# Norms of gathered rows split between VectorE and GpSimd, new orders around them, and rank matmuls moved behind a row tile

## The diff under test

On GpSimd `scales` made four instructions of each norm: variance plus epsilon, power -0.5, mean times scale, times -1. Now, for all gathered tiles but tile 0, VectorE makes variance plus epsilon (a new tile `vef`) and minus the mean behind its aggregation, and GpSimd the power and the product. `norm_rows`, `early_gelu` and `early_w2` stand in a new order in ScalarE's queue, and the statistics of tile 1 stand ahead of `early_w2(5)` in VectorE's. The two rank matmuls stand behind all four chunks of `x_att(b, 1)`, not ahead of the last.

```diff
 # GpSimd
+            def scales_rows(rs):
+                rr = slice(rs[0], rs[-1] + 1)
+                pool.wait_ge(varf_ok, 1 + 2 * rows_step(rs[0]))
+                pchain(pool.tensor_tensor(rsf[:, rr], vef[:, rr], half_neg[:, 0:len(rs)], ALU.pow))
+                pool.tensor_tensor(nmf[:, rr], nmf[:, rr], rsf[:, rr], ALU.mult).then_inc(nmf_ok, 1)
...
             for r in range(1, TB):
-                pool.wait_ge(varf_ok, r + 1)
-                scales(mvf[:, r:r + 1], rsf[:, r:r + 1], nmf[:, r:r + 1], nmf_ok)
+                scales_rows([r])
             for r in range(TB, RT):
                 gather(r)
             for r in range(TB, RT, 2):
-                pool.wait_ge(varf_ok, rows_step(r) + 1)
-                scales(mvf[:, r:r + 2], rsf[:, r:r + 2], nmf[:, r:r + 2], nmf_ok)
+                scales_rows([r, r + 1])
 # ScalarE
             early_evict(2)
             first_w1(0)
+            norm_rows(1)
             early_evict(3)
             early_gelu(2)
-            norm_rows(1)
-            early_gelu(3)
             early_w2(6)
             norm_rows(2)
+            early_gelu(3)
             take_xgT(1)
+            norm_rows(3)
             early_w2(7)
-            norm_rows(3)
             take_xgT(2)
             take_xgT(3)
 # VectorE, stats_rows
                 for r in rs:
                     ins = dve.bn_aggr(mvf[:, r, :], bnf[:, r, :])
-                ins.then_inc(varf_ok, 1)
+                if rs[0] == 0:
+                    ins.then_inc(varf_ok, 1)
+                    return
+                chain(ins)
+                rr = slice(rs[0], rs[-1] + 1)
+                dve.tensor_scalar(nmf[:, rr], mvf[:, rr, 0], -1.0, None, ALU.mult).then_inc(varf_ok, 1)
+                dve.tensor_scalar(vef[:, rr], mvf[:, rr, 1], EPS, None, ALU.add).then_inc(varf_ok, 1)
 # VectorE, the queue
             early_w2(4)
+            stats_rows([1])
             early_w2(5)
-            stats_rows([1])
             stats_rows([2])
 # TensorE
-            x_att(b, 1, range(1, HC - 1))
+            x_att(b, 1, range(1, HC))
             pe.wait_ge(su_ok, 1)
             pe.wait_ge(g4_ok, B)
             pe.matmul(rank_ps, ones[:, :], su[:, :], start=True, stop=False)
             pe.matmul(rank_ps, neg_below[:, :], ub[:, :], start=False, stop=True).then_inc(rank_done, 1)
-            x_att(b, 1, range(HC - 1, HC))
             x_att(b, 2)
```

More of the change, by code:

```diff
@@ L162, in build @@
         nmf = sb("nmf", [P, RT])
+        vef = sb("vef", [P, RT])
         xg = xrow[:, :, :, :].rearrange("p a t h -> p (a t) h")
```

## The computation

```python
def _layernorm(x, axis=-1, eps=1e-05):
    m = jnp.mean(x, axis=axis, keepdims=True)
    v = jnp.var(x, axis=axis, keepdims=True)
    return (x - m) / jnp.sqrt(v + eps)

# cross-attention on features f = ctx, values = layernorm(x)
query, key = f @ Wq.T + bq, f @ Wk.T + bk
attention = softmax(query @ key.T)
x = x + einsum('bln,bmn->blm', layernorm(x), attention)

# experts, on hidden = layernorm(x) as 2048 rows
logits = hidden @ router_w.T
top_p, top_i = top_k(softmax(logits), 2)
# position of each choice in its expert; kept if below the capacity of 128
h = gelu(buf @ w1.T + b1) @ w2.T + b2          # buf: the rows that were kept
x = x + sum over both choices of (kept ? h * top_p : 0)
```

## Where the time went without the edit

| | before |
|---|---|
| measured time, median of 3 (lowest to highest) | 289.46 us (288.54 to 289.83) |
| profiled execution: own time, span | 288.58 us, 286.8 us |
| granted TensorE clock, mean | 0.995 of full speed |
| busy share of the span | TensorE 96%, VectorE 66%, ScalarE 49%, GpSimd 28% |
| the chain of work that ended last, by engine | TensorE 80%, VectorE 7%, DMA 6%, ScalarE 4%, issue 1% |
| TensorE's busy tenths in 40 equal slices | 7899999999999997999999999999999999999992 |

### Profiler output for the unedited kernel

One profiled execution on the slowest core, in us unless ns is written; L12 is line 12 of the kernel. 1 busy time (PEld: TensorE's weight loads), 2 busy tenths in 40 slices (PEclk: granted clock), 3 DMA queues, 4 the chain that ended last, 5 costly groups with the idle time before them and its releaser, 6 DMA issues.

```text
span 286.8 us, 4016 instructions
## 1 busy us (share of the span) xinstructions
PE 274.3 (96%) x1340; PEld 219.3 (76%) x1340; DVE 188.2 (66%) x431; ACT 139.5 (49%) x252; POOL 80.8 (28%) x108
## 2 busy tenths in 40 slices
PE   7899999999999997999999999999999999999992
PEld 3666778678576875899988888888888888888871
DVE  3789989879879898777754554558753543543541
ACT  4666848738665179557635624324233233333300
POOL 3433494791750058235710000005000000000022
PEclk9999999999999999999999999999999999999997
DMA  6992798937761230400000000002100000000012
GB/s 205 362 378 84 240 367 312 355 145 232 257 221 75 111 110 14 135 22 1 8 2 0 2 0 0 0 0 107 42 0 1 0 0 0 0 0 0 0 39 110
DMA packets 14592, 28.23 MB, mean 98 GB/s; under 512 B 1320, under 2 KB 2088, under 8 KB 14576
## 3 DMA queue, kind: packets, MB, share of 16 engines
q1 hardware_dynamic: 13120, 24.02, 23.8%
q0 software_dynamic: 1456, 4.00, 4.6%
HBM read 21.59 MB, written 6.43 MB: 98 GB/s over the span
## 4 chain that ended last, share of the span: by engine, by line
PE 80%; DVE 7%; DMA 6%; ACT 4%; issue 1%; POOLq 0%; SPq 0%; ACTq 0%
PE E L1042 13%; PE E L1044 12%; PE E L1043 12%; PE X L1042 8%; PE X L1043 7%; PE X L1044 7%; PE P L1044 5%; PE P L1043 5%; PE P L1042 5%; DMA w_raw<-in_w2T 4%; PE P L1068 2%; DVE nmax L681 1%; DMA out<-xrow 1%; DMA wqk_raw<-in_wqkT 1%; DVE att L686 1%; PE X L1082 1%
## 5 line engine op out<-in xcount | busy, mean ns | idle before, releaser
L540 ACT ACTIVATE att<-E,b1c 128x512 f32<-128x512 f32 (+1 forms) x32 | 21.1, 661 | 53.4 <-PE E L1044 53.4
L403 POOL DMA_INDIRECT out<-xrow,id_put x8 | 8.5, 1066 | 130.7 <-DVE xrow L946 129.3
L476 ACT ACTIVATE w_hi<-w_raw 128x512 fp32r<-128x512 f32 (+1 forms) x40 | 25.1, 629 | 35.5 <-PE P L1044 35.1
L899 DVE TENSOR_TENSOR w_lo<-w_raw,w_hi 128x512 fp32r<-128x512 f32 x32 | 22.1, 689 | 14.5 <-ACT w_hi L476 14.4
L894 DVE TENSOR_TENSOR w_lo<-w_raw,w_hi 128x512 fp32r<-128x512 f32 x32 | 21.9, 686 | 4.6 <-ACT w_hi L473 4.3
L1042 PE MATMUL E<-xT_hi,w_hi 128*128 128x512 f32 x64 | 24.9, 389 | 0.0
L1043 PE MATMUL E<-xT_lo,w_hi 128*128 128x512 f32 x64 | 24.9, 389 | 0.0
L1044 PE MATMUL E<-xT_hi,w_lo 128*128 128x512 f32 x64 | 24.9, 389 | 0.0
L473 ACT ACTIVATE w_hi<-w_raw 128x512 fp32r<-128x512 f32 (+1 forms) x40 | 24.7, 622 | 0.0
L1042 PE MATMUL E<-attT_hi,w_hi 128*128 128x384 f32 (+1 forms) x64 | 23.5, 367 | 0.0
L909 DVE CAST q_hi<-att 128x512 fp32r<-128x512 f32 (+1 forms) x16 | 6.6, 410 | 25.4 <-ACT att L540 25.3
(11 more groups left out here) (274 smaller groups left out, 709.3 us busy)
## 6 DMA issues: line engine op xcount, KB each, us to landing
xT_raw<-in_xT SPq DMA_DIRECT2D x4, 1024.0 KB, 6.0
xrow<-in_x SPq DMA_DIRECT2D x4, 1024.0 KB, 8.6
w_raw<-in_w1T SPq DMA_DIRECT2D x4, 1024.0 KB, 8.6
w_raw<-in_w2T SPq DMA_DIRECT2D x4, 1024.0 KB, 11.2
out<-xrow SPq DMA_DIRECT2D x16, 256.0 KB, 4.3
ctx_raw<-in_ctxT SPq DMA_DIRECT2D x2, 512.0 KB, 8.9
ctx_raw<-in_ctxT SPq DMA_DIRECT2D x2, 256.0 KB, 3.3
hot<-in_ctxT SPq DMA_DIRECT2D x1, 512.0 KB, 4.5
```

Of the source, the lines that this page charges most:

```text
L403: pool.indirect_dma_start(out_rows[:, :], bass.IndirectOffsetOnAxis(ap=id_put[:, r:r + 1], axis=0), xg[:, r, :], None, bounds_check=N - 1, ...
L476: act.activation(w2_hi[:, slot], w2_raw[:, bass.ds(f, 1), :].rearrange("p a h -> p (a h)"), ACT.Copy).then_inc(done, 1)
L540: act.activation(g[:, slot, cols], h_ps[slot][:, cols], ACT.Gelu, bias=b1c[:, bass.ds(f, 1)]).then_inc(gelu_ok, 1)
L899: dve.tensor_tensor(w2_lo[:, slot], w2_raw[:, bass.ds(f, 1), :].rearrange("p a h -> p (a h)"), f32(w2_hi[:, slot]), ALU.subtract).then_inc ...
```

## Timing with the edit

About level: a run takes 0.34% less time than it did.

The kernel after takes 288.80 us (median of 20 runs) against 289.65 us (median of 20); the ratio is 0.9966 with a 95% interval of 0.9953 to 0.9978, which makes it 0.98 us faster (0.64 to 1.36 us). One of the 20 runs before took 1560.61 us and is not in the ratio, which is taken over fast runs alone. The profiled execution of after took 288.27 us with a span of 286.5 us. The gain is real and smaller than half a per cent.

What follows compares the result with a forecast made beforehand. TensorE, gapless after 115.09 us, was taken as the bound, so only that start could move. Rank move 0 or 0.1 us lost, norm and order waits mostly moving: 0.3 us gained in sum, 289.2 us forecast, range 288.1 to 290.1 us.

Steps and rivals of the forecast that it cites:

- What bounds the kernel: TensorE runs the feed-forward without gaps after 115.09 us; only its start can move, by at most 2.16 us.
- the sum: All terms up to the main feed-forward together: the waits move rather than go, and 0.3 us is gained.
- the rank move: Last attention batch: TensorE fills its 0.29 us wait, VectorE gets ranks about 0.4 us later; 0, or 0.1 us lost.
- No measurable change: Whole kernel: time within 0.5% of before, chance 0.83; faster by over 0.5% 0.11, slower 0.06.
- its slack: VectorE's 0.36 us of idle time ahead of its last attention row, claimed to be used up by later ranks.
- The norm: Row tile 1: statistics about 0.6 us earlier, two VectorE steps replace two on GpSimd; first norm about 1 us sooner.
- The orders: ScalarE's nearly full queue: fourth eviction and third Gelu about 0.7 us back, row tile 3's turn about 0.6 us forward.
- The slower end that was named: ScalarE stands at row tile 1 for a late gather, holding evictions, Gelus and TensorE about 2 us: 291.4 us; slower 0.06.

## Review

### Why the prediction was right on the outcome, and where its sum was off

The main cause: two of the three parts of the change each free about 0.4 us in the short stretch ahead of the main feed-forward, and the third, the new orders, gives nothing. With the rank matmuls moved alone, the stretch from the last batch's first attention product to the first index matmul (which makes the row numbers for the gathers) fell from 13.81 to 13.39 us. With the norm's arithmetic split alone, the stretch from there to the first main matmul fell from 16.17 to 15.82 us. With both and without the new orders the kernel took 0.9964 of the time before (0.9949 to 0.9980), with the whole change 0.9966 (0.9953 to 0.9978). Over all traces, the first stretch is 13.83 us with the old place of the ranks (mean of four) and 13.39 us with the new (mean of three); the second is 16.30 us with the old norms and orders (mean of 16.17 and 16.43 us) and 15.92 us with the new ones (mean of three). That makes 0.82 us, within the 0.64 to 1.36 us that the times show.

Point by point:

- **What bounds the kernel: right.** The prediction said that TensorE is full after 115.09 us and that only the start of that part can move. From the first main matmul to the end all eight traces take 171.7 to 171.8 us, and neither the kernel before nor the one after has a wait of TensorE listed there.
- **The outcome: right, the size not.** A change of less than half a per cent and a time of 289.2 us (288.1 to 290.1) were forecast; it came out at 288.80 us. But the sum said 0.3 us, and 0.98 us was measured. In the sum the norms and orders gave the 0.3 us and the rank move nothing. The first of these came out near its size, 0.25 us in the trace of after (0.38 us by the means above), though out of other parts: the split alone gave 0.35 us and the orders took 0.1 us back. What the sum missed is the rank move's 0.41 us; the rest up to 0.98 us is within the interval of the times and no trace resolves it. "No measurable change" did not hold either, as the interval of the ratio (0.9953 to 0.9978) lies clear of 1. That the time fell inside the range owes something to luck, as the range was 2 us wide.
- **The rank move: wrong step, 0 or 0.1 us lost forecast, 0.41 us gained.** It was assumed that VectorE gets the ranks 0.4 us later and uses up its slack. VectorE does not look for the ranks until it has finished an attention row of 0.73 us that stands ahead of them in its queue. In the kernel before, the rank matmuls were done 0.30 us before VectorE took up the ranks (91.17 and 91.47 us); moved, they end at 91.73 us, and VectorE's rank step starts at 91.82 us, right behind the row. So VectorE lost nothing, and TensorE got back 0.45 us, not 0.29: from the last product ahead of the rank matmuls (start 90.28 us) to the next product (91.03 us) it had taken 0.75 us, and in the kernel after 0.30 us (91.29 to 91.59 us). All of this lies ahead of the rank matmuls, which start 0.68 us after that product before and 0.23 us after it now; the wait is listed from the end of a record of 0.39 us, while products without a wait start 0.23 us apart, so 0.16 us of it is hidden. With the ranks one chunk later still, VectorE waited 0.58 us and the stretch grew from 13.40 to 14.06 us, so it is the row that covers the move, and it covers little more than the one chunk.
- **The norm: wrong step.** The first norm was to come about 1 us sooner, and came 0.69 us sooner (9.56 to 8.87 us after the index matmuls). ScalarE's queue was taken as nearly full, so that the waits would move rather than go. It looked full because its instructions overlap in the records (0.62 us long, but 0.52 us apart when nothing holds them back), and the waits were as small as that overlap. In the kernel before, the norms of tiles 1, 2 and 3 ended at 108.48, 110.27 and 112.11 us, and ScalarE used them at 108.52, 110.31 and 112.15 us: GpSimd's four steps a tile set the pace, three times. An estimate from these records: had ScalarE begun each norm 0.10 us before the end of the record ahead of it, as it does when nothing holds it, it would have begun them 0.16, 0.05 and 0.12 us sooner, 0.33 us in all. With the split alone GpSimd's part of the three norms fell from 1.51, 1.71 and 1.75 us to 0.87, 0.83 and 1.24 us, the norms end 0.26, 0.96 and 1.19 us ahead of their use, and the main part starts 0.35 us sooner.
- **The orders: forecast as moves that cancel, and that is nearly so.** The turn of tile 3 did come forward by the 0.6 us forecast (from 14.10 to 13.48 us after the first index matmul), but not by the orders alone: with the split alone it came at 13.74 us, with the orders alone at 14.09 us. The fourth eviction and the third Gelu went back, by 0.98 and 0.96 us instead of the 0.7 forecast. TensorE's waits of 0.72 and 1.15 us became waits of 0.56, 0.43 and 0.17 us. That is 0.71 us less, while the stretch is 0.25 us shorter: TensorE's recorded busy time in it rose from 13.69 to 14.14 us, as its records overlap only where nothing is waited for, so lists of waits cannot be subtracted from each other. Without the orders the stretch is 15.78 and 15.82 us in two traces, with them 15.88 to 15.96 us in three: they cost 0.1 us rather than give anything, and without the split 0.13 to 0.39 us (16.56 us against 16.43 and 16.17 us). By the time alone this 0.1 us cannot be told from nothing.
- **The slower end that was named** needed ScalarE to stand at row tile 1 for a late gather. It did stand there, 0.84 us, but for GpSimd's norm; in the kernel with the new orders and the old arithmetic that was 1.24 us, and the stretch 0.13 to 0.39 us longer. In no trace is a wait listed ahead of VectorE's statistics of tile 1, so the gather was not late and the 2 us forecast for that stay untested.

### What to carry to other kernels

Ahead of a move on one engine, look at what the consumer does at that moment: a result that comes later costs nothing as long as an earlier instruction of the consumer's queue covers it, and here one chunk more uncovered 0.58 us. When a queue looks full, compare the end of each producer with the start of its consumer: gaps of a constant 0.04 us over three tiles showed that GpSimd set the pace, although no idle time was listed. Putting an instruction that waits at the head of an in-order queue holds all that stands behind it, so a new order is tried by itself and kept only if the trace shows that it gives something.

### What the runs showed of the hardware

GpSimd's small steps take longer while VectorE subtracts two tiles of SBUF. The power of one column took 0.58 us beside VectorE's statistics (in the kernel after with the old orders put back) and 0.95 us in the kernel after, where the new order of VectorE puts the subtraction of a W2 block beside it. First the statistics and their power, then the subtraction and its power:

```profile
107.07 0.68 DVE L759 BATCH_NORM_STATS2 bnf<-xrow 128x6 f32<-128x512 f32 x1
...
107.24 0.58 POOL L365 TENSOR_TENSOR rsf<-vef,half_neg 128x1 f32<-128x1 f32 x1 [2.15 <-DVE vef L769]
```

```profile
106.30 0.69 DVE L969 TENSOR_TENSOR w_lo<-w_raw,w_hi 128x512 fp32r<-128x512 f32 x1
...
106.47 0.95 POOL L365 TENSOR_TENSOR rsf<-vef,half_neg 128x1 f32<-128x1 f32 x1 [1.54 <-DVE vef L769]
```

With the new orders and the ranks put back the same pair gave 0.95 us again, with the ranks one chunk later 0.96 us; GpSimd's step that adds epsilon took 0.57 us beside such a subtraction in the kernel with the orders alone, and 0.23 us in the kernel before. Over all eight traces, 18 of the 24 powers of tiles 1 to 3 have at most 0.14 us of such a subtraction beside them and took 0.55 to 0.58 us; the other six have 0.43 to 0.52 us beside them and took 0.74 to 0.96 us. The add of epsilon for tile 3 began 0.03 us ahead of a subtraction in the kernel before and took 0.21 us; in the kernel with the rank matmuls moved alone it began 0.02 us behind the same subtraction and took 0.75 us:

```profile
110.36 0.21 POOL L341 TENSOR_SCALAR nmf<-mvf 128x1 f32<-128x1 f32 x1
110.39 0.69 DVE L957 TENSOR_TENSOR w_lo<-w_raw,w_hi 128x512 fp32r<-128x512 f32 x1 [0.55 <-ACT w_hi L476]
```

```profile
110.69 0.69 DVE L957 TENSOR_TENSOR w_lo<-w_raw,w_hi 128x512 fp32r<-128x512 f32 x1 [0.50 <-ACT w_hi L476]
110.71 0.75 POOL L341 TENSOR_SCALAR nmf<-mvf 128x1 f32<-128x1 f32 x1
```

So with statistics that start 0.66 us sooner the first norm came only 0.69 us sooner, although two of GpSimd's steps had gone. The Trainium skill, GPSIMD Engine Reference, "1. Specifications", says that GpSimd's interfaces to SBUF are shared with VectorE and contended by VectorE instructions with two SBUF inputs; these traces agree, with 0.95 against 0.58 us. Beside VectorE's subtraction of a turned row tile, one of whose operands is TensorE's output in PSUM, a step took its usual 0.23 us (111.88 us in the kernel before). No run here separates that cause from others by changing the subtraction alone.
